# Two attentions written out without loops, and a ring of three PSUM banks in the causal one

**Profile.** The page is one execution under the profiler, slowest core; times in us unless marked ns, Lnnn a source line. Parts: engine busy times, 40 slices in busy tenths (PEclk is TensorE's granted clock), DMA queues, the critical chain, the costliest instruction groups (busy, mean ns, idle before and its releaser), DMA issues. The chain is left out here.

```text
span 3455.4 us, 58040 instructions
## 1 busy us (share of the span) xinstructions
PE 2589.7 (75%) x12725; PEld 1108.8 (32%) x12907; DVE 2459.9 (71%) x4022; ACT 1833.3 (53%) x3582; POOL 1195.5 (35%) x1612
## 2 busy tenths in 40 slices
PE   4697699999996798489999999696744555555475
PEld 3443122222222443133333334284521100100453
DVE  5667788888885667776676667264268999999722
ACT  1212488888885101145455455303227999999321
POOL 1013433333332112167778778802531000000153
PEclk9799799999998698689999999896978999999587
DMA  5001322222222103512212212141121111110012
GB/s 167 0 0 58 88 72 72 73 73 74 73 72 83 33 0 135 178 55 75 77 62 73 74 64 78 55 175 43 37 72 65 32 34 32 34 32 23 25 37 73
DMA packets 180599, 222.47 MB, mean 64 GB/s; under 512 B 54977, under 2 KB 100289, under 8 KB 180033
## 3 DMA queue, kind: packets, MB, share of 16 engines
q1 hardware_dynamic: 142336, 193.72, 17.4%
q0 software_dynamic: 29696, 23.27, 2.9%
q10 hardware_dynamic: 8448, 4.20, 0.4%
HBM read 136.67 MB, written 83.76 MB: 64 GB/s over the span
## 5 line engine op out<-in xcount | busy, mean ns | idle before, releaser
L1073 DVE TENSOR_REDUCE neg_max<-ps 128x1 f32<-128x1024 f32 x512 | 602.2, 1219 | 102.0 <-PE ps L961 102.0
L1429 POOL TENSOR_TENSOR acc<-acc,prob 128x512 f32<-128x512 f32 (+3 forms) x640 | 581.3, 945 | 145.5 <-PE ps L1275 114.0
L1040 ACT ACTIVATE prob<-ps 128x512 f32<-128x512 f32 x1024 | 556.3, 602 | 101.6 <-PE ps L975 91.3
L1846 DVE TENSOR_REDUCE neg_max<-ps 128x1 f32<-128x1024 f32 x512 | 579.3, 1210 | 5.1 <-PE ps L1829 5.1
L1869 ACT ACTIVATE ps<-ps,neg_max 128x1024 f32<-128x1024 f32 x512 | 557.1, 1088 | 9.4 <-DVE neg_max L1846 9.4
L1829 PE MATMUL ps<-k_stack,q_stack 128*128 128x512 bf16 x992 | 304.3, 387 | 290.7 <-ACT ps L1869 272.9
L1353 ACT ACTIVATE prob<-ps 128x512 f32<-128x512 f32 (+3 forms) x640 | 273.3, 476 | 326.5 <-PE ps L1259 158.1
L1398 DVE TENSOR_REDUCE neg_max<-ps 128x1 f32<-128x128 f32 (+7 forms) x512 | 387.9, 758 | 17.5
L975 PE MATMUL ps<-q_stack,k_stack 128*128 128x512 bf16 x945 | 298.1, 386 | 18.7 <-ACT prob L1040 8.9
L1396 DVE TENSOR_TENSOR ps<-ps,mask_qk 128x128 f32<-128x128 f32 x512 | 150.6, 294 | 209.4 <-PE ps L1249 208.9
L985 PE MATMUL ps<-prob,v 128*32 128x512 f32 x2048 | 280.5, 620 | 3.1 <-ACT prob L1040 0.7
(11 more groups left out here) (291 smaller groups left out, 3906.2 us busy)
## 6 DMA issues: line engine op xcount, KB each, us to landing
q_stack<-q_parts SPq DMA_DIRECT2D x576, 48.0 KB
k_stack<-k_parts SPq DMA_DIRECT2D x576, 48.0 KB
o_quads<-o_out SPq DMA_DIRECT2D x64, 256.0 KB
v_heads<-v_out SPq DMA_DIRECT2D x4, 4096.0 KB
v<-v_heads SPq DMA_DIRECT2D x32, 512.0 KB
o_pairs<-o_out SPq DMA_DIRECT2D x64, 256.0 KB, 5.2
num<-o_pairs SPq DMA_DIRECT2D x8, 2048.0 KB
q_parts<-parts SPq DMA_DIRECT2D x24, 384.0 KB
```

Of the source, the lines that this page charges most:

```text
L1040: nc.scalar.activation(prob[:, m % RING, :], ps[:, bank(m), :], ACT.Exp).then_inc(exped.sem, 1)
L1073: nc.vector.tensor_reduce(neg_max[:, i.slot(2), m:m + 1], ps[:, first:first + 2, :].rearrange("p b n -> p (b n)"), AX.X, ALU.max, negate=T ...
L1429: nc.gpsimd.tensor_tensor(sums, sums, weights(j, u, h), ALU.add).then_inc(added.sem, 1)
L1846: nc.vector.tensor_reduce(neg_max[:, i.slot(2), qt:qt + 1], ps[:, 2 * (qt % 4):2 * (qt % 4) + 2, :], AX.XY, ALU.max, negate=True).then_inc ...
```

**Starting point.**

| What | Value |
| --- | --- |
| Time, median of 3 runs | 3458.62 us (3445.15 to 3458.74) |
| Time of the profiled execution | 3457.07 us |
| Its span | 3455.4 us |
| Mean granted TensorE clock | 0.907 |
| TensorE busy | 2589.7 us (75%) |
| VectorE busy | 2459.9 us (71%) |
| ScalarE busy | 1833.3 us (53%) |
| GpSimd busy | 1195.5 us (35%) |
| Exponentials of the full attention (L1040), 1024 | 556.3 us |
| Exponentials of the causal attention (L1353), prob alone, 640 | 273.3 us |
| Additions of the causal attention (L1429), 640 | 581.3 us |

**Task.**

```python
# full attention: head size 8, q and k of 8 numbers
scores = jnp.einsum('bqhd,bkhd->bhqk', q * SCALE, k)
probs = jax.nn.softmax(scores, axis=-1)
out = jnp.einsum('bhqk,bkhd->bqhd', probs, v)

# causal attention: keys and values of 64 numbers a head
att = jnp.einsum('bthl,bshl->bhts', qc, k) * SCALE
att = jnp.where(causal[None, None], att, -jnp.inf)
att = jax.nn.softmax(att, axis=-1)
y = jnp.einsum('bhts,bshl->bthl', att, v)
```

**Patch.** Every step of both attentions is written out, on all engines. In the causal attention the second scores, the turned maxima and the sums go around a ring of three banks in a fixed order of 27 places (24 scores, the maxima after the eighth, the sums after the sixteenth, one place empty); the bank that the maxima and sums had alone becomes the third of the ring. TensorE issues three scores before the weighing of a couple of units and one after it, instead of two and two, and the sums come one couple later.

```diff
@@ -934,13 +934,7 @@
 
         def run(eng, step):
 
-            last = HEADS + 2
-            for c in range(4):
-                step(Head(0, c), c)
-            with eng.Fori(1, HEADS // 4 - 1) as turn:
-                for c in range(4):
-                    step(Head(turn, c), None)
-            for c in range(HEADS - 4, last + 1):
+            for c in range(HEADS + 3):
                 step(Head(0, c), c)
 
         def there(n, h):
@@ -1105,11 +1099,7 @@
                                             ALU.subtract).then_inc(split.sem, 1)
 
                 load_low(Head(0, 0))
-                with pool.Fori(0, HEADS // 4 - 1) as turn:
-                    for c in range(4):
-                        load_low(Head(turn, c + 1))
-                        split_shift(Head(turn, c))
-                for c in range(HEADS - 4, HEADS):
+                for c in range(HEADS):
                     if c + 1 < HEADS:
                         load_low(Head(0, c + 1))
                     split_shift(Head(0, c))
@@ -1169,13 +1159,16 @@
     KTS = SEQ // P
     CH = SEQ // GROUP
     VD = LATENT
-    SMALL, LARGE, S2, OB, MISC = 0, 1, 3, 5, 7
+    SMALL, LARGE, S2, OB = 0, 1, 3, 6
+    RING2 = 3
     units = [(kt, c) for kt in range(KTS) for c in range(CH) if kt * P < (c + 1) * GROUP]
     NU = len(units)
     FIRST = CH
     ADDS = 2 * (NU - FIRST)
     COUPLES = NU // 2
     RING = 5
+    turns = list(range(8)) + ["max"] + list(range(8, 16)) + ["sums"] + list(range(16, 2 * NU)) + [None]
+    assert len(turns) % RING2 == 0
     order = [0, 7, 1, 6, 2, 5, 3, 4]
     NQ = 2 * KTS
     LOADS = 16 * (4 * PARTS + 1)
@@ -1214,18 +1207,17 @@
                 return acc[:, j.slot(2), h, u, o:GROUP]
             return prob[:, (u - FIRST) % RING, h, o:GROUP]
 
+        def bank(what):
+
+            return S2 + turns.index(what) % RING2
+
         def max_banks(m):
             qt = order[m % KTS]
             return qt, (SMALL if qt * P < GROUP else LARGE)
 
         def run(eng, step):
 
-            for c in range(4):
-                step(Head(0, c), c)
-            with eng.Fori(1, NP // 4 - 1) as turn:
-                for c in range(4):
-                    step(Head(turn, c), None)
-            for c in range(NP - 4, NP + 3):
+            for c in range(NP + 3):
                 step(Head(0, c), c)
 
         def there(n, lag):
@@ -1250,19 +1242,36 @@
                                                   k[0:STACK, h, c * GROUP:c * GROUP + n], start=True, stop=True)
                     op.then_inc(s1_mm.sem, 1)
 
-                def second_scores(j, u):
+                def wait_for_bank(what, j, n):
+
+                    at = turns.index(what)
+                    freed = turns[at - RING2]
+                    if freed is None:
+                        freed = turns[at - 2 * RING2]
+                    if freed == "max":
+                        if there(n, 1):
+                            m_read.wait(pe, (j - (-1)).times(1))
+                    elif freed == "sums":
+                        if there(n, 3):
+                            sum_read.wait(pe, (j - 1).times(1))
+                    elif at < RING2:
+                        exped.wait(pe, j.times(2 * NU, freed - 2 * NU))
+                    else:
+                        exped.wait(pe, j.times(2 * NU, freed))
+
+                def second_scores(j, t, n):
+                    u, h = divmod(t, 2)
                     kt, c = units[u]
                     o = offset(u)
                     diagonal = kt * P >= c * GROUP
-                    for h in (0, 1):
-                        exped.wait(pe, j.times(2 * NU, 2 * u + h - 2))
-                        op = nc.tensor.matmul(ps[:, S2 + h, o:GROUP], ks[j.slot(4)][:, h, kt * P:(kt + 1) * P],
-                                              qs[j.slot(4)][:, h, c * GROUP + o:(c + 1) * GROUP], start=True,
-                                              stop=not diagonal)
-                        if diagonal:
-                            op = nc.tensor.matmul(ps[:, S2 + h, o:o + P], S.ident_b[:], S.mask_kq[:],
-                                                  start=False, stop=True)
-                        op.then_inc(s2_mm.sem, 1)
+                    wait_for_bank(t, j, n)
+                    op = nc.tensor.matmul(ps[:, bank(t), o:GROUP], ks[j.slot(4)][:, h, kt * P:(kt + 1) * P],
+                                          qs[j.slot(4)][:, h, c * GROUP + o:(c + 1) * GROUP], start=True,
+                                          stop=not diagonal)
+                    if diagonal:
+                        op = nc.tensor.matmul(ps[:, bank(t), o:o + P], S.ident_b[:], S.mask_kq[:],
+                                              start=False, stop=True)
+                    op.then_inc(s2_mm.sem, 1)
 
                 def weigh(j, couple):
                     exped.wait(pe, j.times(2 * NU, 4 * couple + 3))
@@ -1275,22 +1284,23 @@
                             nc.tensor.matmul(ps[h * VD:(h + 1) * VD, OB + c, offset(u):GROUP], v, weights(j, u, h),
                                              start=kt == 0, stop=kt == (c + 1) * GROUP // P - 1).then_inc(pv_mm.sem, 1)
 
-                def sum_up(j, turned):
+                def sum_up(j, n):
                     added.wait(pe, j.times(ADDS, ADDS - 1))
-                    if turned:
-                        m_read.wait(pe, turned.times(1))
+                    if there(n, 2):
+                        wait_for_bank("sums", j - (-1), n)
                     for h in (0, 1):
                         for c in range(CH):
-                            n = h * CH + c
-                            op = nc.tensor.matmul(ps[n * 32:(n + 1) * 32, MISC, :], ones[:], acc[:, j.slot(2), h, c, :],
+                            t = h * CH + c
+                            op = nc.tensor.matmul(ps[t * 32:(t + 1) * 32, bank("sums"), :], ones[:], acc[:, j.slot(2), h, c, :],
                                                   start=True, stop=True)
                     op.then_inc(sum_mm.sem, 1)
 
-                def turn_shift(h):
+                def turn_shift(h, n):
                     split.wait(pe, h.times(1))
                     m_read.wait(pe, h.times(1, -1))
-                    sum_read.wait(pe, h.times(1, -3))
-                    nc.tensor.transpose(ps[0:SR, MISC, 0:P // 2].bitcast(BF16),
+                    if there(n, 2):
+                        wait_for_bank("max", h - 1, n)
+                    nc.tensor.transpose(ps[0:SR, bank("max"), 0:P // 2].bitcast(BF16),
                                         shift[:, h.slot(2)].rearrange("p h s t -> p (h s t)"),
                                         S.ident_b[:]).then_inc(m_mm.sem, 1)
 
@@ -1304,23 +1314,24 @@
                     pieces = iter(range(NQ))
                     for k in range(COUPLES):
                         if two:
-                            second_scores(j, 2 * k)
+                            for t in range(4 * k, 4 * k + 3):
+                                second_scores(j, t, n)
                         if one:
                             first_scores(i, next(pieces))
                         if k == 0 and there(n, 3):
                             weigh(i - 3, COUPLES - 1)
                         if k > 0 and two:
                             weigh(j, k - 1)
+                        if one and k < NQ - 2 * COUPLES:
+                            first_scores(i, next(pieces))
                         if two:
-                            second_scores(j, 2 * k + 1)
+                            second_scores(j, 4 * k + 3, n)
                         if one:
                             first_scores(i, next(pieces))
-                            if k < NQ - 2 * COUPLES:
-                                first_scores(i, next(pieces))
                         if k == 1 and there(n, 1):
-                            turn_shift(i - 1)
-                        if k == 2 and there(n, 3):
-                            sum_up(i - 3, i - 1 if there(n, 1) else None)
+                            turn_shift(i - 1, n)
+                        if k == 3 and there(n, 3):
+                            sum_up(i - 3, n)
 
                 run(pe, step)
 
@@ -1350,7 +1361,7 @@
                                     elif n != 2:
                                         pv_mm.wait(act, (j - 1).times(2 * NU, 2 * (u + RING) + h))
                                         added.wait(act, (j - 1).times(ADDS, 2 * (u - FIRST + RING) + h))
-                                    nc.scalar.activation(weights(j, u, h), ps[:, S2 + h, offset(u):GROUP],
+                                    nc.scalar.activation(weights(j, u, h), ps[:, bank(2 * u + h), offset(u):GROUP],
                                                          ACT.Exp).then_inc(exped.sem, 1)
                         if k == 0 and there(n, 3):
                             pv_mm.wait(act, (i - 3).times(2 * NU, 2 * NU - 1))
@@ -1360,14 +1371,14 @@
                             m_mm.wait(act, h.times(1))
```

(4 more changed lines are left out.)

**Outcome.** New time over old: 0.9821, so faster.

The changed kernel takes 3393.6 us, median of 8 runs (3382.4 to 3397.31), against 3454.23 us for the kernel before, median of 8 (3445.15 to 3458.74): the ratio is 0.9821 with a 95% interval of 0.9805 to 0.9837, some 61 us less. The execution profiled after took 3384.48 us, with a span of 3382.6 us.

The account below looks back on a forecast made before the run. The prediction took TensorE to set the pace in both attentions. Causal loops 27, full-attention loops 12 and third bank 48 us sum to 87 us saved, giving 3372 us, with a range of 3330 to 3420 us.

Parts of the forecast that it names:

- The loops of the causal attention: Causal attention, loops written out: five turns of about 4.3 us and 0.2 us on some 24 pairs save 27 us.
- The loops of the full attention: Full attention, loops written out: fourteen turns, 0.8 us over per four heads with a turn, save about 12 us.
- The third bank: Second scores of causal attention: TensorE waits less for ScalarE's exponentials, 1.5 us off each of 32 pairs, 48 us.
- The other side: Both attentions: slow code fetch costs 1 us on 64 heads, 4 us on 32 pairs, about 3560 us; slower: chance 0.04.

**Why the prediction was right.**

The time, 3393.6 us, lies in the range of 3330 to 3420 us and the direction was right; the likeliest time, 3372 us, was 22 us too low. Two of the three terms came out as forecast; the third was mis-sized.

The main cause of the 61 us is that the loops were written out. With that alone the kernel took 3409.83 us against 3455.22 us (ratio 0.9865, 0.9845 to 0.9886), and the full and the causal attention lost 11.9 and 27.4 us. The ring of three banks with its new order gives the rest: on top of the written-out loops 20.2 us in the causal attention (689.4 to 669.3 us).

The loops of the causal attention, 27 us forecast: right. The term was read as five gaps of 4.3 us at the turns of the loop and 0.2 us a pair of heads, and with the loops alone written out it measured 27.4 us, with every steady pair at 22.37 us. The prediction did not say whose turn it was. It is ScalarE's: with the loops written out on ScalarE alone all the gaps vanish and the causal attention falls from 716.9 to 687.5 us; on TensorE alone they stay, and it is 719.8 us. TensorE sets the pace of a pair, but a score needs its bank read by ScalarE, and with two banks there is no lead to spend on a turn (with three it stands 0.9 us at one instead of 2.07). At the turn that was taken apart ScalarE stands 2.40 us and TensorE 2.07 us, which is 1.9 us more than at the same place without a turn; then TensorE's work runs at a lower granted clock (0.57; the weighing of the values takes 3.31 instead of 2.00 us), 1.6 us more. Together they are nearly all of the 3.6 us that this turn cost. The five cost 4.3 us on the mean.

The loops of the full attention, 12 us forecast: right, with 11.9 us measured with the loops alone written out. There TensorE's program is the one that counts: 8.9 us with it alone written out, 2.8 us with ScalarE's alone. Why was not traced.

The third bank, forecast as 1.5 us a pair and 48 us in all: this is the step that failed. It took the wait of a score for the exponential two scores earlier for lost time on TensorE, and counted more than all of TensorE's 1.38 us of idle time in a pair as won. Measured are 0.59 us a pair (22.37 to 21.78 us), 20.2 us in all: 0.30 of it idle time and 0.29 busy time (20.99 to 20.70 us). The wait for the exponentials did shrink, but TensorE's next wait, for VectorE's maxima, took part of its place: the weight loads of the first scores, those of which VectorE takes the maxima, wait 67.3 us for VectorE over 28 pairs, against 28.3 us with two banks and the loops written out. The prediction named VectorE, busy 16.15 of 22.37 us, only as less busy than TensorE, and had no term for it; but TensorE hands it work into few banks and must wait if it comes back early. How much that costs is seen with VectorE's mask left out: the pair falls on to 21.32 us. And the pair that was forecast, 22.37 less 1.5 us, would have left 0.17 us of idle time beside the 20.70 us for which TensorE is still busy.

The gain of the ring also hangs on the order of issue. With three banks and written-out loops, but the old order (two scores before a weighing and two after it), the pair takes 22.72 us, longer than the 22.37 us with two banks, and TensorE stands 1.8 us a pair for VectorE's maxima instead of 0.7. By the trace part of that comes from the sums of the exponentials, which the change also moves: their 1.06 us of TensorE's work used to fill one of these waits. No run has three banks with the sums left in place, so what the bank gives by itself stays open.

The other side, that straight code is fetched too slowly, did not happen: all steady causal pairs of the changed kernel take 21.78 or 21.79 us, the same to 0.01 us from the second to the twenty-ninth.

Open: what ScalarE does in the 2.40 us of a turn. The Trainium skill, "Advanced Engine Details and Errata", section "Control Flow Timing", gives about 51 ns for a branch and 108 ns for a compare-and-branch; the trace has over twenty times that, so by that page the branch itself is not what costs.

**What to carry to other kernels.**

At a loop turn, look for the engine that stands for nothing that the profile shows, and ask whether the bounding engine waits on it within a buffer or two: writing out that one program may be all of what the loops give (ScalarE's alone gave 29.4 us in the causal attention, all programs together 27.4). It need not be the same engine in each stage: in the full attention it was TensorE's, 8.9 of 11.9 us. Gains that remove the same stall don't add up: loops and ring gave 27.4 and 32.1 us alone and 47.6 us together. Here a further bank in part only moved the bounding engine on to its next wait: look at what else it hands over, and space that out, before counting the wait as won. And when a change also moves a piece of work, ask which wait that work was filling.

**What the runs showed of the hardware.**

At each of five loop turns ScalarE stood 2.38 to 2.54 us for nothing that the profile shows; with its program written out it did not. TensorE's granted clock fell after short pauses: after 2.07 us of standing still, 1.5 us of work at 1.00 and 1.00 us more of standing still it was 0.57 over the next 3.3 us, so for part of them at 1.2 and not 2.4 GHz. With the ring of three banks and the loops kept TensorE stood 0.87 to 0.96 us at a turn; at two of the five turns the clock fell and the turn cost 2.5 us, at the other three it stayed at 1.00 and the turn cost 1.0 us. The long straight code costs nothing that shows: pairs repeat to 0.01 us, while the instruction queues moved 1.38 and 0.80 MB instead of 0.64 and 0.65 MB, and 49535 instructions ran instead of 58040.
